# Two products of a fixed 128x512 operand added to every turn of the third attention of a four-block kernel

### What does this kernel compute?

```
x = x + tanh(g_xattn[2]) * xattn(layernorm(x), ctx, ctx, mask, Wq, bq, Wk, bk, Wv, bv)

q = querys @ Wq.T + bq          # querys: 8 x 512 x 256
k = keys @ Wk.T + bk            # keys = values = ctx: 8 x 64 x 256
v = values @ Wv.T + bv
scores = einsum('bnd,bmd->bnm', q, k)
scores = where(mask == 0, -1e9, scores)
weights = softmax(scores, axis=2)
out = einsum('bnm,bmd->bnd', weights, v)
```

### Which lines change?

`keep_warm` multiplies the constant identity (128x128) with the stage's `wq` weights (128x512) into bank 7 of PSUM. The stage doesn't use that bank, and nobody reads the product. It is called at the head of each of the nine turns, and once more behind the scores.

```diff
@@ -1635,8 +1635,12 @@
     pe.wait_ge(s.sems["setup"], 1)
     e.pe_transpose_xn(pe, s, 0)
 
+    def keep_warm():
+        nc.tensor.matmul(PS[:, 7, :], e.ident, s.wq.rearrange("p k n -> p (k n)"), start=True, stop=True)
+
     def turn(i, par, first=False, ahead=True, drain=False):
 
+        keep_warm()
         if not drain:
             pe.wait_ge(s.xnT_ready, KD * (i + 1))
             wait_for(pe, s.sems["shifted_ready"], i - 1)
```

### What does the profiler show before the change?

The page is one execution under the profiler, slowest core; times in us unless marked ns, Lnnn a source line. Parts: engine busy times, 40 slices in busy tenths (PEclk is TensorE's granted clock), DMA queues, the critical chain, the costliest instruction groups (busy, mean ns, idle before and its releaser), DMA issues.

```text
span 2669.7 us, 38656 instructions
## 1 busy us (share of the span) xinstructions
PE 2437.1 (91%) x13932; PEld 1597.7 (60%) x13932; DVE 1350.2 (51%) x2984; ACT 932.9 (35%) x2194; POOL 590.7 (22%) x548
## 2 busy tenths in 40 slices
PE   7997999999898998988999889987984999999998
PEld 4444776766666665445665654544543677777776
DVE  6886555754455456874221643338875233223222
ACT  2366555544444442322222212224642222222221
POOL 3234222350000013103221000005355111112111
PEclk8999999999999998999999669998996999999999
DMA  5013001120100010100000049202125222221221
GB/s 189 1 33 107 17 9 49 60 92 17 33 24 25 29 32 13 66 1 16 0 1 30 4 149 330 86 0 103 35 72 213 73 33 33 33 33 33 35 35 24
DMA packets 73754, 144.52 MB, mean 54 GB/s; under 512 B 11592, under 2 KB 62536, under 8 KB 71120
## 3 DMA queue, kind: packets, MB, share of 16 engines
q1 hardware_dynamic: 41280, 100.94, 11.0%
q0 software_dynamic: 16368, 26.23, 5.0%
q10 hardware_dynamic: 15936, 15.03, 1.9%
HBM read 107.42 MB, written 71.09 MB: 67 GB/s over the span
## 4 chain that ended last, share of the span: by engine, by line
PE 75%; DVE 12%; issue 6%; ACT 4%; POOL 1%; DMA 1%; another core or an unknown queue 1%; ACTq 0%; DVEq 0%; POOLq 0%; SPq 0%
PE PS L2079 12%; PE PS L2101 7%; PE PS L1475 4%; PE PS L1465 4%; PE PS L2498 4%; PE PS L1806 3%; PE PS L1817 3%; PE PS L2510 3%; PE PS L2532 3%; PE PS L586 3%; PE PS L2558 2%; PE PS L2567 2%; PE PS L2593 2%; DVE mem L1100 2%; PE PS L2603 2%
## 5 line engine op out<-in xcount | busy, mean ns | idle before, releaser
L2079 PE MATMUL PS<-mem,ctx2T 128*128 x1136 | 349.8, 461 | 2.0 <-ACT ctx2T L2142 1.2
L2079 PEld LDWEIGHTS PS<-mem,ctx2T 128*128 128x128 f32 x1136 | 211.2, 191 | 108.7 <-issue 4.1
L2261 POOL DMA_INDIRECT out_x<-xnT,moe_small x71 | 110.4, 1555 | 483.2 <-ACT xnT L2156 483.2
L2225 DVE TENSOR_TENSOR ctx2T<-PS,ctx2T 128x352 f32<-128x352 f32 x142 | 74.5, 525 | 242.1 <-PE PS L2079 242.1
L2101 PE MATMUL PS<-mem,moe_small 128*128 x852 | 195.7, 379 | 1.1 <-DVE moe_small L2233 1.1
L2101 PEld LDWEIGHTS PS<-mem,moe_small 128*128 128x128 f32 x852 | 156.4, 190 | 19.9 <-issue 1.4
L1105 DVE RECIPROCAL mem<-PS 128x512 f32<-128x512 f32 x48 | 160.8, 3350 | 11.0 <-PE PS L655 10.9
L2878 DVE TENSOR_REDUCE moe_small<-PS 128x2 f32<-128x1024 f32 x64 | 78.5, 1226 | 145.8 <-PE PS L2558 138.0
L2715 ACT ACTIVATE mem<-PS,moe_small 128x512 f32<-128x512 f32 x128 | 86.7, 682 | 160.2 <-DVE moe_small L2878 143.2
L1100 DVE TENSOR_REDUCE mem<-PS 128x32 f32<-128x2048 f32 x48 | 109.9, 2289 | 60.2 <-PE PS L611 55.9
L2230 DVE COPY moe_small<-PS 128x512 f32<-128x512 f32 x71 | 49.1, 692 | 173.9 <-PE PS L2089 173.9
(11 more groups left out here) (368 smaller groups left out, 4718.4 us busy)
## 6 DMA issues: line engine op xcount, KB each, us to landing
slots<-in_trash_rows SPq DMA_DIRECT2D x8, 4290.0 KB
mem<-in_L_ffn_experts SPq DMA_DIRECT2D x8, 2176.0 KB, 8.4
xn<-unit_rows SPq DMA_DIRECT2D x15, 512.0 KB, 3.8
xn<-slots ACTq DMA_DIRECT2D x53, 130.0 KB, 2.1
x_all<-in_x SPq DMA_DIRECT2D x8, 512.0 KB, 8.4
mem<-unit_rows SPq DMA_DIRECT2D x8, 512.0 KB
out_x<-x_all ACTq DMA_DIRECT2D x8, 512.0 KB
unit_rows<-moe_small SPq DMA_DIRECT2D x7, 512.0 KB, 2.9
```

What stands on the lines that cost most here:

```text
L2079: last = nc.tensor.matmul(PS[:, 1 + 2 * g + half, 0:HE], m.rowT[:, j % 2, k, :], w[:, :, at:at + HE], start=k == 0, stop=k == KD - 1)
L2261: nc.gpsimd.indirect_dma_start(s.T["out"], bass.IndirectOffsetOnAxis(s.token[:, j % 4:j % 4 + 1], 0), m.result[:, j % 4, :], None, compute ...
```

### What were the times without the change?

| | |
|---|---|
| time, median of 3 runs | 2653.34 us (2653.15 to 2654.3) |
| profiled execution, its own time | 2671.75 us |
| its span in the trace | 2669.7 us |
| granted TensorE clock, mean over the span | 0.954 |
| TensorE matmul busy | 2437.1 us (91%) |
| VectorE busy | 1350.2 us (51%) |
| ScalarE busy | 932.9 us (35%) |
| GpSimd busy | 590.7 us (22%) |

### Did it help?

Run time stayed within half a per cent, down by 0.37%.

| | before | after |
|---|---|---|
| time, median of 7 runs each | 2653.70 us (2652.97 to 2656.00) | 2646.53 us (2635.68 to 2647.92) |
| ratio after / before | | 0.9963, 95% interval 0.9948 to 0.9978 |
| profiled execution, its own time | 2671.75 us | 2647.05 us |
| its span | 2669.7 us | 2645.0 us |
| granted TensorE clock over the span | 0.954 | 0.967 |

The change makes the kernel faster: the medians differ by 7.2 us (0.27%), the means by 9.8 us (0.37%, the ratio of the table), as two of the seven executions of after were clearly shorter. The two profiled spans differ by 24.7 us, but most of that is not the change: the first profile of before was taken of an execution 18 us longer than the median.

A forecast was written before the change was run, and what follows sets the result against it. The prediction took TensorE at 1.2 GHz to bound the stage's turns, with VectorE next at full clock. About seven turns saving 1.0 us each gave 2653.3 - 7 = 2646 us, range 2640 to 2668.

The forecast's parts named there:

- TensorE at 1.2 GHz sets a turn of before: In the stage's steady turns TensorE is the limit, busy 9.69 of 10 us at a granted clock of 0.50.
- VectorE is the limit once the clock is up: At full clock VectorE bounds a turn at 9.4 us, with TensorE busy about 72% of it.
- The size of a turn: Window 1500:1552 was taken as five turns: 10.4 us a turn, of which VectorE waits about 1.0 us for output products.
- Seven turns save 1.0 us each: With the clock mostly up, about seven turns of the stage save 1.0 us each: 2653.3 - 7 = 2646 us.
- Wide and dense products raise the clock: In the turns, the added products, one extending the output products' run, make the clock rise and mostly stay up.
- The other side: The turns stay at 1.2 GHz; 18 products of 1.74 us add about 30 us, for 2683 us; slower 0.22.

### Why was the prediction right?

The prediction was 2646 us and the time 2646.5 us. The main cause of the outcome is the one it named: the added products lift TensorE's clock in the third attention from 1.2 to 2.4 GHz in most turns and in the tail (the last batch's scores to the end of its output products), and the gain is small because VectorE stands close behind. The granted clock in 1520 to 1530 us of the span was 0.50 before and 1.00 after, a turn of 10.78 us became one of 9.65 us where the clock was up, and the stage took 106.6 us before and 99.1 us after in the profiles. Where the saving lies was forecast wrongly, though, and that the total came within 0.5 us is luck.

- **TensorE at 1.2 GHz sets a turn of before.** It held, with one addition. Turns took 10.78 us in both profiles of before, at a granted clock of 0.50, and leaving out two of VectorE's mask operations changed them by 0.01 us. The normalisation on VectorE does lie in the loop: TensorE waits 0.3 us a turn for its rows.
- **VectorE is the limit once the clock is up.** It held. With the change, a turn at full clock takes 9.65 us from one output addition to the next, and VectorE waits for no product in it; with two mask operations left out it takes 8.73 us, the 0.92 us of those two operations less. TensorE is busy 81% of such a stretch, where 72% was forecast.
- **The size of a turn.** The prediction counted 52 us as five turns and had 10.4 us before and 9.4 us after. They are 10.78 and 9.65; the difference, 1.1 us, is close to the 1.0 it used.
- **Seven turns save 1.0 us each.** This is the term that was mis-sized. The seven steps from one turn's scores to the next turn's save 68.9 - 64.0 = 4.9 us, since in one of them the clock fell back to 1.2 GHz and it took 12.94 us, 2.1 more than before. The tail behind them was left out of the sum: at full clock it saves 14.56 - 11.06 = 3.5 us. The first product costs 0.8 us ahead of the first turn. Together -4.9 - 3.5 + 0.8 = -7.6 us. The total came out right because the errors cancelled.
- **Wide and dense products raise the clock.** Width was not needed. With products of 16 columns in place of 512 the kernel took 2643.6 us, and of 64 columns 2646.5 us; both reached the full clock in the fifth step, again in the seventh and in the tail. But with the wide products the clock rose in the first turn and was up in most, so the stage came to 99.1 us, against 100.8 us with 64 columns and 101.2 with 16 (106.6 before). The wide ones also cost more: the tail is 11.06 us with them and 9.1 to 9.5 us with the thin ones, at full clock but for the very end. That the whole time with 16 columns is the shortest of these comes from the part behind the stage, 1080.9 us where the kernel with wide products took 1086.2, and why is open.
- **The other side: products on a TensorE that stays at 1.2 GHz.** It exists. With only the product behind the scores the kernel took 2654.6 us, no gain: the clock was up in four steps, but two in which it fell took 12.0 us and the tail, at 1.2 GHz, 18.24 us, 3.7 more than before. The price of a product there, 1.84 us, is near the 1.74 us that the prediction took.

What stays open is what exactly lifts the clock. With the thin products TensorE had no idle stretch left in its turns at 1.2 GHz (10.00 of 10 us busy, before 9.68). That alone does not explain the rise: with 16 columns TensorE was busy, by its records, for 39 us on end at a clock of 0.50 before it came, with 512 columns for 14 us. The products add instructions and columns as well, and no run took these apart. What makes it fall is no clearer: in the changed kernel a wait of 1.88 us for the normalised rows was followed by 1.2 GHz in one turn, and one of 1.86 us by full clock in another.

The Trainium skill, page "TensorE: Matmul & The Clock Gate", section "HAM oscillation — how this bites in real kernels", describes a loop whose waits for DMA in every turn throttle TensorE again, so that the work behind the wait starts slow. The traces agree in part: they show such turns, with waits for VectorE (a wait of 2.31 us, then transposes of 2.30 us against 1.74 us at full clock with 16 columns), but also the wait of 1.86 us without a fall, and a kernel before that stays at 1.2 GHz with waits of 0.3 us a turn.

Also open is why two of seven runs of the changed kernel took 2635.7 and 2639.4 us. Their mean clock over the span was 0.973 and 0.971, that of the others 0.967 to 0.968, so TensorE spent less time at 1.2 GHz in them, but neither was profiled. The turn that fell back can be only a part of it: the three steps at and behind it took 31.5 us, and at 9.65 us each they would take 29.0, an estimated 2.5 us less.

### What carries over to other kernels?

Where a stage's granted clock is 0.50 while TensorE looks nearly always busy, a few spare products can lift it. Thin and wide ones are both worth a run: here the thin ones raised the clock later and cost less, and saved 5.4 to 5.8 us in the stage where two wide ones saved 7.5 and a single wide one, at the head of a turn, 8.1 in one of its shorter runs. Mind them where nothing overlaps them, as in a drain: at 1.2 GHz a wide one cost 1.84 us there. A run that leaves them out of the drain alone was not made. Before counting on the halved TensorE time, read from VectorE's waits how far the next limit is: here a turn fell by 1.1 us and not by the 4.6 us that TensorE's own records of a turn shrank (10.8 to 6.2 us without the added products). Sum the head and the tail of a stage too: the tail alone gave 3.5 us of 7.6. And compare the changed stage as well as the whole kernel: the part behind it, the same in all kernels, differed by up to 5 us between profiles.

### What did the runs show of the hardware?

A TensorE that was busy 92 to 97% of the time in each 10 us from 1500 to 1560 us stayed at 1.2 GHz for those 60 us, and two added products of 16 columns a turn were enough to bring it to 2.4 GHz in two of seven steps and most of the tail. Being busy without a gap did not do it at once: with those products TensorE stayed at 1.2 GHz through 39 us without an idle stretch. The pattern of rise and fall is not noise: the steps were alike within 0.1 us in two profiles of before (2671.75 and 2654.74 us), though the stage began 10 us apart in them, and in the runs with 64 and with 16 columns.
